# A graph network in one kernel: half-empty gathers left out in four layers, and the rounds of the join overlapped by one

**Profiler page.** How to read it: one execution, slowest core, us unless ns; L and a number is a source line. 1 busy time by engine, 2 the same in 40 slices (tenths; PEclk the granted TensorE clock), 3 DMA queues, 4 the chain that set the end, 5 groups by cost and what they waited for, 6 DMA issues and landing times. The chain is left out here.

```text
span 8105.7 us, 73810 instructions
## 1 busy us (share of the span) xinstructions
PE 3327.5 (41%) x15180; PEld 2657.1 (33%) x15181; DVE 5585.2 (69%) x11215; ACT 1258.9 (16%) x2734; POOL 5360.7 (66%) x4985
## 2 busy tenths in 40 slices
PE   3444544445667766112222100000155555555444
PEld 3233333334666666011111000000044444444333
DVE  7578888883333434788888677777767887777444
ACT  4101111110111111000000000010122232223111
POOL 0666766666777776777777677777667777776301
PEclk7767676777888888555555555555577777777666
DMA  2345555542332322333333233333233333332100
GB/s 82 91 133 166 166 156 165 157 125 82 89 86 82 88 84 59 88 95 92 91 100 88 59 91 94 87 96 91 71 92 107 108 104 101 107 99 81 51 6 9
DMA packets 489231, 773.98 MB, mean 95 GB/s; under 512 B 298796, under 2 KB 319767, under 8 KB 485436
## 3 DMA queue, kind: packets, MB, share of 16 engines
q0 software_dynamic: 265920, 667.09, 29.6%
q10 hardware_dynamic: 20536, 77.34, 2.5%
q1 hardware_dynamic: 202688, 28.69, 2.3%
HBM read 823.08 MB, written 46.52 MB: 107 GB/s over the span
## 5 line engine op out<-in xcount | busy, mean ns | idle before, releaser
L1021 POOL DMA_INDIRECT gat_rows<-scratch_gat,gat_index x1856 | 1858.3, 1001 | 583.7 <-issue 545.1
L1934 POOL DMA_INDIRECT m_rows<-scratch_gat,m_index x928 | 1219.7, 1314 | 507.0 <-issue 272.9
L1467 POOL DMA_INDIRECT rel_rows<-scratch_x,rel_index x928 | 1016.3, 1095 | 295.4 <-issue 281.8
L1021 POOL DMA_INDIRECT conv_rows<-scratch_kv,conv_index x928 | 931.5, 1004 | 420.8 <-issue 253.8
L1317 PE MATMUL conv_ps<-conv_work,k_ident 128*128 128x256 f32 x1856 | 680.9, 546 | 748.9 <-DVE conv_work L1100 678.2
L724 PE MATMUL gat_ps<-k_ident,gat_cur 128*128 128x128 f32 x100 | 34.4, 448 | 2127.9 <-DVEq L1184 1201.4
L1317 PEld LDWEIGHTS conv_ps<-conv_work,k_ident 128*128 128x128 f32 x1856 | 520.4, 287 | 909.8 <-issue 719.9
L724 PEld LDWEIGHTS gat_ps<-k_ident,gat_cur 128*128 128x128 f32 x100 | 14.4, 203 | 2163.5 <-DVEq L1184 1219.7
L1732 PE MATMUL rel_ps<-rel_factor,rel_rows 128*128 128x128 f32 x3712 | 595.8, 336 | 274.8 <-DMA rel_rows<-scratch_x,rel_index 274.3
L1732 PEld LDWEIGHTS rel_ps<-rel_factor,rel_rows 128*128 128x128 f32 x3712 | 577.9, 249 | 287.2 <-DMA rel_rows<-scratch_x,rel_index 183.7
L1112 DVE TENSOR_REDUCE gat_red<-gat_work 128x256 f32<-128x2048 f32 x182 | 652.2, 3583 | 0.0
(11 more groups left out here) (488 smaller groups left out, 7568.2 us busy)
## 6 DMA issues: line engine op xcount, KB each, us to landing
m_bc<-scratch_bc ACTq DMA_DIRECT2D x25, 2048.0 KB, 8.7
gat_rows<-scratch_gat,gat_index POOLq DMA_INDIRECT x1856
conv_rows<-scratch_kv,conv_index POOLq DMA_INDIRECT x928
rel_rows<-scratch_x,rel_index POOLq DMA_INDIRECT x928
m_rows<-scratch_gat,m_index POOLq DMA_INDIRECT x928
scratch_runs<-e_runs_sb ACTq DMA_DIRECT2D x1, 6453.1 KB
scratch_runs<-e_runs_sb SPq DMA_DIRECT2D x1, 6437.5 KB
scratch_kv<-p_row ACTq DMA_DIRECT2D x25, 256.0 KB, 2.5
```

The lines of the kernel that those rows point to most:

```text
L1021: pool.indirect_dma_start(out=rows[b][:, s, :], out_offset=None, in_=table, in_offset=bass.IndirectOffsetOnAxis(ap=index[b][:, s:s + 1], a ...
L1467: pool.indirect_dma_start(out=rows[b][:, g, :], out_offset=None, in_=dr["x1"], in_offset=bass.IndirectOffsetOnAxis(ap=index[b][:, g:g + 1] ...
L1934: pool.indirect_dma_start(out=rows[b][:, s, :], out_offset=None, in_=dr["gat3"], in_offset=bass.IndirectOffsetOnAxis(ap=index[b][:, s:s + ...
```

**Old kernel.**

| what | value |
|---|---|
| median of 3 runs | 8107.87 us (8107.5 to 8110.19) |
| the profiled execution | 8107.49 us, span 8105.7 us |
| VectorE busy | 5585.2 us (69%) |
| GpSimd busy | 5360.7 us (66%) |
| TensorE busy | 3327.5 us (41%) |
| 7650 to 8100 us (join): VectorE, TensorE, ScalarE busy | 198.19, 215.91, 77.38 of 450 us |
| 4400 to 5500 us (attention): VectorE, GpSimd busy | 838.92, 808.41 of 1100 us |
| 800 to 1650 us (conv): VectorE, GpSimd busy | 732.55, 581.50 of 850 us |
| VectorE's idle time before a conv tile's first instruction, at 1203.38 us | 1.44 us |

**Task.**

```python
e = leaky_relu(el[src] + er[dst], 0.2)
a = exp(e - max) / sum_over_edges_of(dst)
out[dst] += feat[src] * a
```

```python
h_local = layer_norm(elu(agg + x + gat_b))
h_attn  = layer_norm(x + y)
gate = sigmoid(h_local @ wl.T + h_attn @ wg.T)
h    = gate * h_local + (1 - gate) * h_attn
ff   = relu(h @ ff1_w.T + ff1_b) @ ff2_w.T + ff2_b
out  = layer_norm(layer_norm(h + ff) + x)
```

**Patch.** The schedule that is computed on the chip gets two more rows. They say for each tile whether the second half (slots 4 to 7) of its last chunk holds any edge, and how many such halves were whole in the tiles before. Where the half is empty and the tile has at least three chunks, GpSimd leaves its four gathers out under a condition; VectorE and SyncE compute the count that they wait for from the same words. VectorE and the others go on to compute all 8 slots. This is done in the convolution, the two attention layers and the last layer. The join is cut into parts, and the first parts of round i+1 (both normalised inputs, their transposes, the gate) are put among those of round i on every engine; `between` is a new buffer, `forward_taken` a new semaphore.

```diff
+    def read_halves(self, read, row, t):
+        word = read(row, t, 0, (CHUNKS_MAX // 2 << 6) + 63)
+        self.last_whole, self.whole_tails, self.whole_pairs = word & 1, (word >> 1) & 31, word >> 6
+    def whole_now(self, j, b):
+        if b == TAIL_BUF:
+            return self.last_whole
+        return (self.pairs > j + 1) | self.last_whole | self.tail
+    def landed_before(self, j, b):
+        if not self.halves or b not in (1, TAIL_BUF, SECOND):
+            return self.uses(j, b) * (2 * HALF)
+        return self.uses(j, b) * HALF + (self.whole_pairs + j if b == 1 else self.whole_tails + self.firsts(b)) * HALF
+    def landed(self, j, b):
+        if not self.halves or b not in (1, TAIL_BUF, SECOND):
+            return (self.uses(j, b) + 1) * (2 * HALF)
+        now = 1 if b == SECOND else self.whole_now(j, b)
+        return self.landed_before(j, b) + HALF + now * HALF
+def gather_slots(pool, w, j, b, one):
+    for s in range(S // 2):
+        one(s)
+    if b not in (1, TAIL_BUF):
+        for s in range(S // 2, S):
+            one(s)
+        return
+    with pool.If(w.whole_now(j, b) > 0):
+        for s in range(S // 2, S):
+            one(s)
...
-                sp.wait_ge(gathered[b], 16 + u * 16 * S)
+                sp.wait_ge(gathered[b], 16 + w.landed_before(a, b))
...
-                v.wait_ge(gathered[b], 16 + (u + 1) * 16 * S)
+                v.wait_ge(gathered[b], 16 + w.landed(a, b))
...
 the join, TensorE
-            with tile_loop(nc, pe, 0, T // B) as i:
+            turn_local(0)
+            gate(0, None)
+            with tile_loop(nc, pe, 0, T // B - 1) as i:
+                hidden_units(i)
+                turn_local(i + 1)
+                forward(i)
+                gate(i + 1, i + 1)
+            hidden_units(T // B - 1)
+            forward(T // B - 1)
...
 the join, ScalarE
+            with tile_loop(nc, act, 0, T // B - 1) as i:
+                copy_turned(i, 3, ht, region[1])
+                elu(i + 1)
+                relus(i, (0, 1))
+                take_root(i * 4 + 3)
+                relus(i, (2, 3))
+                copy_turned(i + 1, 1, hlt, region[0])
+                take_root(i * 4 + 4)
+                copy_turned(i + 1, 2, hat, region[1])
+                take_root(i * 4 + 5)
+                take_root(i * 4 + 6)
+                open_gate(i + 1)
...
 the join, VectorE
+            both_sides(st, 0, 0)
+            with tile_loop(nc, v, 0, T // B - 1) as i:
+                st = new_steps(v, sems["steps"])
+                mix(st, i)
+                both_sides(st, i + 1, i * 4 + 2)
+                out_rows(st, i, i * 4 + 4)
+            st = new_steps(v, sems["steps"])
+            mix(st, T // B - 1)
+            out_rows(st, T // B - 1, T // B * 4 - 2)
```

More of the change, by code:

```diff
@@ L392, in fetch_nodes @@
         more, cum_more, all_records = sb("f_more", [1, T]), sb("f_cummore", [1, T]), sb("f_allrecords", [1, T])
+        free, half = sb("f_free", [1, T]), sb("f_half", [1, 3, T])
+        whole, wholes = sb("f_whole", [1, 2, T]), sb("f_wholes", [1, 2, T])
         has_more, long_tiles = sb("f_hasmore", [1, T]), sb("f_longtiles", [1, 1])
@@ L455, in _ @@
             st.do(v.tensor_copy(kp["sched"][:, COUNT, 0:T], per[:, 0, :]))
+            st.add(v.tensor_scalar(free[:], per[:, 0, :], float(S), float(-S // 2), ALU.mult, ALU.add))
+            st.add(v.tensor_scalar(half[:, 0, :], per[:, 0, :], 3.0, None, ALU.is_ge))
+            st.do(v.tensor_tensor(half[:, 1, :], per[:, 1, :], per[:, 2, :], ALU.subtract))
+            st.do(v.tensor_tensor(free[:], free[:], first[:], ALU.is_ge))
+            st.do(v.tensor_tensor(half[:, 0, :], half[:, 0, :], free[:], ALU.mult))
+            st.do(v.tensor_tensor(half[:, 1, :], half[:, 1, :], half[:, 0, :], ALU.mult))
+            st.do(v.tensor_tensor(half[:, 2, :], half[:, 0, :], half[:, 1, :], ALU.subtract))
+            st.add(v.tensor_scalar(half[:, 0, :], half[:, 0, :], -1.0, 1.0, ALU.mult, ALU.add))
+            st.do(v.tensor_tensor(whole[:, 0, :], per[:, 2, :], half[:, 2, :], ALU.subtract))
+            st.do(v.tensor_tensor(whole[:, 1, :], per[:, 1, :], per[:, 2, :], ALU.subtract))
+            st.do(v.tensor_tensor(whole[:, 1, :], whole[:, 1, :], half[:, 1, :], ALU.subtract))
+            for k in range(2):
+                st.do(v.tensor_tensor_scan(wholes[:, k, :], whole[:, k, :], zero[:], 0.0, ALU.add, ALU.add))
+                st.do(v.tensor_tensor(wholes[:, k, :], wholes[:, k, :], whole[:, k, :], ALU.subtract))
+            st.do(v.scalar_tensor_tensor(half[:, 0, :], wholes[:, 1, :], 2.0, half[:, 0, :], ALU.mult, ALU.add))
+            st.do(v.scalar_tensor_tensor(half[:, 0, :], wholes[:, 0, :], 64.0, half[:, 0, :], ALU.mult, ALU.add))
+            st.add(v.tensor_copy(kp["sched"][:, WHOLE, 0:T], half[:, 0, :]))
+            st.do(v.scalar_tensor_tensor(half[:, 0, :], tile_no[:], -64.0, half[:, 0, :], ALU.mult, ALU.add))
+            st.do(v.tensor_scalar(kp["sched"][:, LATER_WHOLE, 0:T], half[:, 0, :], 64.0, None, ALU.add))
             for k in (CHUNKS, RECORDS, USES):
@@ L797 @@
 HANDED = {"conv": "x1", "gat1": "gat2", "gat2": "gat3"}
-CHUNKS, RECORDS, USES, COUNT, CODE, TAILS, LATER, LATER_CODE, MORE, MORE_AT, WORD = range(11)
+CHUNKS, RECORDS, USES, COUNT, CODE, TAILS, LATER, LATER_CODE, MORE, MORE_AT, WORD, WHOLE, LATER_WHOLE = range(13)
 TAIL_BITS = 5
@@ L809, with __init__ @@
 TAIL_BUF = 2
-class Visit:
-    def __init__(self, eng, kp, t):
+FIRST_BUF, SECOND = 3, 4
+HALF = 16 * (S // 2)
+assert T < 32
+class Halves:
+    def read_halves(self, read, row, t):
[24 more added lines that the diff above has]
+            one(s)
+class Visit(Halves):
+    def __init__(self, eng, kp, t, halves=False):
         def read(row, at, least, most):
@@ L828, in __init__, with firsts @@
         self.chunks_end = self.chunks + count
+        self.halves = halves
+        if halves:
+            self.read_halves(read, WHOLE, t)
+    def firsts(self, b):
+        return 0
     def uses(self, j, b):
@@ L835, in chunk, with __init__, read @@
         return self.chunks + j * 2 + (0 if b == TAIL_BUF else b)
[L838 to L848, removed]
+class Stay(Halves):
+    def __init__(self, eng, kp, t, halves=False):
+        def read(row, at, least, most):
+            return eng.value_load(kp["sched"][0:1, row, bass.ds(at, 1)], min_val=least, max_val=most)
+        code = read(LATER_CODE, t, 0, (CHUNKS_MAX // 2 << TAIL_BITS) + T)
+        later = read(LATER, t, 0, E // S + 2)
         self.t, self.later = t, code >> TAIL_BITS
@@ L853, in __init__, with firsts @@
         self.chunks = self.later + self.records + t
+        self.halves = halves
+        if halves:
+            self.read_halves(read, LATER_WHOLE, t)
+    def firsts(self, b):
+        return self.t + (1 if b == TAIL_BUF else 0)
     def uses(self, j, b):
@@ L886, in stay, with visit @@
         chunk(w, w.pairs, TAIL_BUF)
-def visit(eng, kp, t, chunk, in_first=None):
-    w = Visit(eng, kp, t)
+def visit(eng, kp, t, chunk, in_first=None, halves=False):
+    w = Visit(eng, kp, t, halves)
     if in_first is None:
@@ L998, in load_record @@
                 sp.dma_start(extras[b][:], record[:, 1, :]).then_inc(extras_in[b], 16)
-            visit(sp, kp, 0, load_record)
+            visit(sp, kp, 0, load_record, halves=True)
             with tile_loop(nc, sp, 1, T) as t:
-                visit(sp, kp, t, load_record)
+                visit(sp, kp, t, load_record, halves=True)
         @block.gpsimd
@@ L1019, in gather, with one @@
                 pool.sem_inc(pace, 1)
-                for s in range(S):
+                def one(s):
                     pool.indirect_dma_start(
@@ L1024, in gather @@
                         bounds_check=limit, oob_is_err=False).then_inc(gathered[b], 16)
+                gather_slots(pool, w, a, b, one)
             def scatter(t):
@@ L1046, in _ @@
             for t in range(2):
-                visit(pool, kp, t, gather)
+                visit(pool, kp, t, gather, halves=True)
             with tile_loop(nc, pool, 2, T) as t:
-                visit(pool, kp, t, gather, first_pair(t - 2))
+                visit(pool, kp, t, gather, first_pair(t - 2), halves=True)
             if handed:
@@ L1193, in tile @@
             def tile(t, first):
-                w = Visit(v, kp, t)
+                w = Visit(v, kp, t, halves=True)
                 st = new_steps(v, steps)
@@ L1903, in load_record @@
                     "k p (w s) -> p (k w) s", s=S)
-                sp.wait_ge(gathered[b], 16 + n * 16 * S)
+                sp.wait_ge(gathered[b], 16 + w.landed_before(j, b))
                 sp.sem_inc(pace, 1)
@@ L1912, in _ @@
             with tile_loop(nc, sp, 0, T) as t:
-                w = Stay(sp, kp, t)
+                w = Stay(sp, kp, t, halves=True)
                 load_record(w, 0, FIRST_BUF)
@@ L1937, in gather @@
                         bounds_check=limit, oob_is_err=False).then_inc(gathered[b], 16)
```

(76 more changed lines are left out.)

**Predicted.** It took engines working by turns to bound the join, and GpSimd's unbroken gathers the attention layers. 8108 - 156 (join) - 80 (attention) + 30 (conv) = 7902; predicted 7900 us, range 7820 to 7965.

**After the run.** Change in run time: -1.0%.

The kernel after the change takes 8025.29 us (median of 4 runs, 8022.96 to 8026.3), before it 8109.03 us (8107.5 to 8115.71): ratio 0.9895, 95% interval 0.9878 to 0.9912. It is shorter by about 84 us, where 208 us were forecast and at least 143 us by the range. That is 1.05%; a change counts as faster here from 2% on, so this is "same", to which the prediction gave 0.02, and the saving is small but clear of the spread of the runs. The profiled execution took 8025.29 us, its span is 8023.4 us.

What follows compares the result with a forecast made beforehand.

Steps and rivals of the forecast that it cites:

- The join: Join: overlapping the next round's inputs and gate makes a round 53 us, not 92.0; four rounds save 156 us.
- The number of gathers: Each gather layer: 12 of 25 tiles leave out 4 gathers, 62 us of GpSimd a layer.
- the gain in the attention layers: Two attention layers: fewer gathers shorten VectorE's waits for rows, 40 us a layer, 80 us in all.
- The price of the arithmetic: Conv: added loads and register arithmetic cost VectorE 0.3 us a chunk and 0.6 us a tile, 30 us lost.
- In the last layer: Last layer: GpSimd already waits for VectorE (188.1 us), so nothing won from gathers and none net lost.
- The way named for the other side: Register work ahead of 464 chunks costs VectorE 0.8 us each, gathers win nothing: 8323 us; chance of slower 0.03.

**Why the prediction was wrong.**

**The main cause.** The change made the kernel 84 us faster, and no more, because part of the join's 154 us was spent on bookkeeping: VectorE computes in its own instruction stream, ahead of the wait of a chunk, how many gathers must have landed. With that count and all its loads in place but no gather left out, the kernel took 8061.33 us; with the new join alone, 7956.91 us. The bookkeeping costs 104 us, and leaving out 52 of 928 gathers in each of four layers brings back 36 us. With the count moved from VectorE to ScalarE in conv and the two attention layers, and the last layer as before the change, the kernel took 7893.93 us; conv then took 1443.2 us, as with the join alone (1443.7 us). The trace of the kernel after shows the count itself: 1185 register instructions on VectorE in those three layers, 117.0 us, none of it under a VectorE instruction that executes, since in the program a count stands behind a wait for VectorE's own last step.

**The join was predicted right.** The forecast was a round of 53 us in place of 92 us, and 156 us saved over four rounds. Measured: 52.3 to 54.1 us in the four rounds from mix to mix, and 472.4 us of join became 318.8 us, 153.6 us less. The mechanism was right, not only the number: from the end of the mix 34 us passed until the forward product was there (32 forecast), and the output rows took 17 us (17 to 18 forecast). VectorE's waits of 29.12 and 14.98 us in a round fell to 4.57 and 0.85 us.

**The number of gathers was right.** "Half of the tiles", 12 of 25, were forecast; 13 were left out.

**The step that failed is the gain in the attention layers.** The forecast took 40 us a layer, 80 us in all, from VectorE's 233.4 us of waiting for rows, and charged no arithmetic there. Measured: the two layers became 13.9 us longer, which makes 94 us of the some 124 us by which the forecast missed. Against the kernel with the new join alone (2611.8 us in these layers) the count without leaving anything out adds 38 us (2649.7 us), and leaving the gathers out takes only 26 us off that (2623.7 us). The wait for rows did shrink, from 233.4 to 62.8 us, but VectorE's whole idle time before that instruction went only from 251.9 to 225.2 us, and that at the start of a tile rose from 87.6 to 123.3 us. The slack that the prediction meant to harvest was the very time in which the new arithmetic could hide, and much of it was spent on that: with the count and no gather left out, VectorE waited for rows 131.7 us where it waited 235.6 us with the join alone.

**The gain itself was also too large, a little.** With the count on ScalarE the attention layers took 2549.8 us, 62 us less than the 2611.8 us with all gathers, not 80 us. GpSimd was spared 104 gathers of 1.3 us, 135 us. Where the rest went is read from waits and was not tested: GpSimd then waits 82.2 us for VectorE, in place of 17.8 us with the join alone, and VectorE waits 102.9 us for ScalarE's signal, in which late rows and the hand-over are not told apart.

**The price of the arithmetic came out near in conv, in part by luck, and it counted in one layer of four.** The prediction put 30 us on conv, at 0.3 us a chunk and 0.6 us a tile; 37.3 us were measured. No row that it names gives these two prices, and over conv's 116 chunks and 25 tiles they make 50 us, not 30. In the trace the gap at the start of a tile grew by 0.58 us in the mean; the gap grew by 0.59 us at second chunks, 0.54 us at later chunks of buffer 1 and 0.12 us at tails, 64 chunks in all, and not at the other 52, whose count is the old one. So the price a tile was right, the price a chunk too low, and the number of chunks too high.

**In the last layer** the prediction said that nothing is won and none lost, and 14.8 us were lost. With the count and nothing left out it took 1795.5 us, with the join alone 1767.8 us: 28 us of bookkeeping. Leaving the gathers out took 11.5 us off that. That VectorE's share is the cause there too is read from the trace, in which its idle time before the logits grows from 103.7 us (join alone) to 133.3 us (count and nothing left out) and that at the start of a tile from 53.8 to 68.9 us; moving the count away was not tried in that layer.

**The sum again, with measured terms.** Join -154; bookkeeping +104 (conv 37.5, attention 37.9, last 27.7: the count with nothing left out, less the join alone); gathers under it -36 to -40; about +4 us ahead of conv: -82 to -86 us. The forecast's own terms make -206 us (-156 -80 +30). Of the 120 to 124 us by which the forecast missed, some 74 us are bookkeeping that was not charged, some 42 us gathers overpriced, and the rest the start and the join.

**The way named for the other side** (register work of 0.8 us at each of 464 chunks, nothing won by the gathers, 8323 us) named the right mechanism and the wrong size: 104 us over 464 chunks is 0.22 us each, the gathers won 36 us, and the join more than paid for it.

**One page bears on this.** The Trainium skill, in Perfetto Trace Analysis, section Sequencer Loop, says that an engine's sequencer pushes engine instructions into a queue and executes control instructions itself. The traces here agree: the gaps of up to 1.07 us come where a wait and register work stand between two VectorE instructions, and on GpSimd, which has gathers of 1.00 us to work off, the register work of its condition leaves no gap of its own.

**What to carry to other kernels.**

A wait whose count has to be computed can cost the engine that computes it, whether or not the shortcut is taken; price it by the idle time that the trace shows ahead of such waits, in every stage that gets it, look whether it stands behind another wait of the same engine, and give it to an engine with time to spare. An engine's wait for data is not only a gain to be had from faster data: it also hides that engine's own bookkeeping, and it can be spent only once. Where two engines are nearly in balance, work taken from one is worth at most the slack of the other, tile by tile.

**What the runs showed of the hardware that was not expected.**

- A few register operations are dear on VectorE and leave no mark on GpSimd, whose share is a shorter expression and a condition. VectorE's gap ahead of a later chunk of buffer 1 in conv went from 0.31 to 0.89 us, and in one tile from 0.03 to 1.07 us. On GpSimd, in the attention layers with the condition in place and all gathers issued, the gaps before the fifth gather of a chunk, which comes behind the condition, sum to 70.7 us over 232 chunks, as before the change. In the kernel after, 718 of the 1095 instructions of its condition began while a gather was executing.
- One word of the schedule costs VectorE 0.31 us to load into a register at the start of a tile, and 0.70 us with the register work around it (1228.19 to 1228.89 us in the kernel after, in the conv tile whose timeline stands above); the gap there grew by 0.69 us.
- Handing the wait to ScalarE, with one more signal a chunk, cost conv nothing that can be seen: 1443.2 us against 1443.7 us with the join alone, though it also leaves gathers out, which under the count brought conv 2 us (1481.2 to 1479.1 us).
